# Softmax row sums inverted in a compact form through DRAM, in both attentions of a two-layer block

### Which function is being tuned?

```python
# layer 0: 16 heads of 64; the last 4 context tokens form a second, small attention
s = jnp.einsum('bhid,bhjd->bhij', q, k) * SCALE      # 2048 x 1597 scores per head
p = jax.nn.softmax(s, axis=-1)
o = jnp.einsum('bhij,bhjd->bhid', p, v)
...
x = x + (out + out_ipa) @ Wo + bo + lora
h = jnp.square(jax.nn.relu(layernorm(x) @ W_fc.T)); y = h @ W_proj.T
# 5 steps of a spiking recurrence over y, averaged, added to x
...
# layer 1: 16 heads of 16 over all 1601 context tokens, then a two-matrix network
attn = jax.nn.softmax(scores, axis=-1)
out = jnp.einsum('bhnm,bmhd->bnhd', attn, v)
x = x + relu(out @ W1 + b1) @ W2 + b2
# then a feed-forward part with 16-bit fake quantisation
```

### Which lines change?

Row sums (one row per head) are written from SBUF to a DRAM buffer, read back with the 512 queries on 128 partitions (`compact`), inverted there by VectorE, written to DRAM, and read back with each row broadcast over its head's partitions (`recip`); GpSimd multiplies, in both attentions. SyncE issues these transfers between its prefetches of the next group. In the first attention the spread by TensorE and its copy by ScalarE stay; in the second the transposes, the spread and its copy go. The join of the first attention moves from the end of a block to behind look 3 of the next; the reciprocal stands behind look 20 (first attention) or look 10 (second). The first looks of an attention wait for the loads of head 0 alone. In the first feed-forward part, the transposes and queries of the block before come behind `contract`.

```diff
-    TAIL_AT = {8: "spread"} if own_sum else {4: "sums", 12: "spread"}
-    INVERT_AT = 3
+    TAIL_AT = {8: "spread"} if own_sum else {}
+    JOIN_AT, INVERT_AT = 3, 20 if own_sum else 10
+    APPLY_AFTER = 4
...
+        def apply(pool, n):
+            pool.wait_ge(recip_in, n * (16 * hp) + 16 * hp)
+            pool.wait_ge(out_copied, n + 2)
+            cols = bass.ds(n * BLK, BLK)
+            nc.gpsimd.tensor_tensor(attn[:, cols], attn[:, cols] if own_sum else outs[:], recip[:], ALU.mult).then_inc(attn_done, 1)
...
-                with pool.Fori(0, N) as n:
+                for k in range(ADDS[0]):
+                    add_chunk(pool, nc.gpsimd, 0, k, 0)
+                with pool.Fori(0, N - 1) as n:
                     for k in range(ADDS[0]):
-                        add_chunk(pool, nc.gpsimd, 0, k, n)
+                        add_chunk(pool, nc.gpsimd, 0, k, n + 1)
+                        if k == APPLY_AFTER:
+                            apply(pool, n)
+                apply(pool, N - 1)
...
+            def fetch_sums(n):
+                if own_sum:
+                    sp.wait_ge(spread_copied, n + 2)
+                else:
+                    sp.wait_ge(out_copied, n + 2)
+                sp.dma_start(rows[0], (spread_sums if own_sum else outs)[0:P:width, :]).then_inc(sums_out, 16)
+                sp.wait_ge(sums_out, n * 16 + 48)
+                sp.dma_start(compact[:], rows[0].rearrange("j (p k) -> p j k", k=TPB)).then_inc(compact_in, 16)
+
+            def spread_inverse(n):
+                sp.wait_ge(inverted, n + 1)
+                sp.dma_start(rows[1].rearrange("j (p k) -> p j k", k=TPB), inverse[:]).then_inc(inverse_out, 16)
+                sp.wait_ge(inverse_out, n * 16 + 16)
+                sp.wait_ge(attn_done, n + 2)
+                for j in range(hp):
+                    sp.dma_start(recip[width * j:width * (j + 1), :], rows[1, j].partition_broadcast(width)).then_inc(recip_in, 16)
...
+            FETCH_AFTER, SPREAD_AFTER = (1, 4) if own_sum else (0, 2)
+            PER_BLOCK = -(-loads // (BLOCKS - 1))
...
-                    for d, copy in enumerate(group_copies(i * 2 + 2 + par, par)):
-                        sp.wait_ge(values_done, i * (2 * BLOCKS * KCH) + (BLOCKS * (par + 1) + 1) * KCH + PACED * d)
-                        start(sp, [copy], stacked[par])
+                    nexts = list(enumerate(group_copies(i * 2 + 2 + par, par)))
+                    for b in range(BLOCKS):
+                        n = i * (2 * BLOCKS) + BLOCKS * (par + 1) + b
+                        for k in range(PER_BLOCK):
+                            for d, copy in nexts[PER_BLOCK * b + k:PER_BLOCK * b + k + 1]:
+                                sp.wait_ge(values_done, i * (2 * BLOCKS * KCH) + (BLOCKS * (par + 1) + 1) * KCH + PACED * d)
+                                start(sp, [copy], stacked[par])
+                            if k == FETCH_AFTER:
+                                fetch_sums(n - 1)
+                            if k == SPREAD_AFTER:
+                                spread_inverse(n - 1)
...
             def invert(n):
-                dve.wait_ge(sums_turned, n + 1)
-                src = ps[:, bank_of("sums", 0), :].rearrange("p (q j r) -> p q j r", q=TPB, j=hp)[:, :, :, 0]
-                nc.vector.reciprocal(by_query[:], src).then_inc(recip_done, 1)
-
-            def normalise(n):
-                dve.wait_ge(spread_copied, n + 2)
-                nc.vector.reciprocal(recip[:], spread_sums[:]).then_inc(recip_done, 1)
-                dve.wait_ge(recip_done, n + 3)
-                dve.wait_ge(out_copied, n + 2)
-                cols = bass.ds(n * BLK, BLK)
-                nc.vector.tensor_tensor(attn[:, cols], attn[:, cols], recip[:], ALU.mult).then_inc(attn_done, 1)
+                dve.wait_ge(compact_in, n * 16 + 16)
+                nc.vector.reciprocal(inverse[:], compact[:]).then_inc(inverted, 1)
+
+            def join(n):
+                for a in range(ADDERS):
+                    dve.wait_ge(sums_added[a], n * ADDS[a] + 2 * ADDS[a])
+                nc.vector.tensor_tensor(sums[1][:], sums[0][:], sums[1][:], ALU.add).then_inc(sums_joined, 1)
...
                     reduce_look(k, n + 1)
-                    if not own_sum and k == INVERT_AT:
-                        invert(n)
+                    if last is not None and k == INVERT_AT:
+                        invert(last)
+                    if own_sum and last is not None and k == JOIN_AT:
+                        join(last)
...
-                if last is not None:
-                    normalise(last)
...
-                if own_sum:
-                    for a in range(ADDERS):
-                        dve.wait_ge(sums_added[a], n * ADDS[a] + 2 * ADDS[a])
-                    nc.vector.tensor_tensor(sums[1][:], sums[0][:], sums[1][:], ALU.add).then_inc(sums_joined, 1)
...
-            start(act, first_looks[1::2], looks_in)
+            for j in range(2):
+                start(act, first_looks[j][1::2], looks_in[j])
...
@@ def first_ffn
                 expand(b)
+                contract(b)
                 if b >= 1:
+                    turn_x(1, b - 1)
                     query(b - 1)
-                contract(b)
...
+        S.rows = dram("rows", (2, 4, BLK), F32)
```

More of the change, by code:

```diff
@@ L657, in _, with attention @@
             turn_probs(BLOCKS - 1)
-def attention(nc, mem, sem, name, hp, groups, passes, p1_rows, shift, scale, ring, attn, copies, next_loads=None):
+def attention(nc, mem, sem, name, hp, groups, passes, p1_rows, shift, scale, ring, attn, copies, rows, next_loads=None):
     ps = mem.ps
@@ L717, in last_on @@
     def last_on(bank, k, first):
-        return next((i for i in reversed(range(k)) if banks[i] == bank and not (first and items[i][0] in ("sums", "spread"))), None)
+        return next((i for i in reversed(range(k)) if banks[i] == bank and not (first and items[i][0] == "spread")), None)
     last_turn = NS - 1 if rounds == 1 else NS
@@ L734, in attention @@
     places[last_turn, 0] = [len(items) - 1]
-    spread_step = next(st for (st, _), ks in places.items() for k in ks if items[k][0] == "spread")
+    spread_step = next((st for (st, _), ks in places.items() for k in ks if items[k][0] == "spread"), None)
     turn_step = {items[k][1]: st + (where > 1) for (st, where), ks in places.items() for k in ks if items[k][0] == "turn"}
@@ L751, in attention @@
         shifts = sb("shifts", [P, hp * TPB], BF16)
-        spread_sums = sb("spread_sums", [P, BLK])
+        recip, compact, inverse = sb("recip", [P, BLK]), sb("compact", [P, hp, TPB]), sb("inverse", [P, hp, TPB])
         if own_sum:
-            sums, recip = [sb(f"sums{a}", [P, 2, BLK]) for a in range(ADDERS)], sb("recip", [P, BLK])
+            sums, spread_sums = [sb(f"sums{a}", [P, 2, BLK]) for a in range(ADDERS)], sb("spread_sums", [P, BLK])
         else:
-            outs, by_query = sb("outs", [P, BLK]), sb("by_query", [P, TPB, hp])
+            outs = sb("outs", [P, BLK])
         def s(n):
@@ L762, in attention @@
         prepared, ones_set = s("prepared"), s("ones_set")
-        looks_in, stacked = s("looks_in"), [s("stacked0"), s("stacked1")]
+        looks_in, stacked = [s("looks_in0"), s("looks_in1")], [s("stacked0"), s("stacked1")]
         look_ready, look_reduced, shifts_ready = s("look_ready"), s("look_reduced"), s("shifts_ready")
@@ L766, in attention @@
         scores_ready, probs_ready, values_done = s("scores_ready"), s("probs_ready"), s("values_done")
-        sums_added, sums_joined = [s("sums_added0"), s("sums_added1")], s("sums_joined")
+        if own_sum:
+            sums_added, sums_joined = [s("sums_added0"), s("sums_added1")], s("sums_joined")
+            spread_ready, spread_copied = s("spread_ready"), s("spread_copied")
         out_copied = s("out_copied")
-        spread_ready, spread_copied = s("spread_ready"), s("spread_copied")
-        recip_done, attn_done, sums_turned = s("recip_done"), s("attn_done"), s("sums_turned")
+        sums_out, compact_in, inverted = s("sums_out"), s("compact_in"), s("inverted")
+        inverse_out, recip_in, attn_done = s("inverse_out"), s("recip_in"), s("attn_done")
         block = ctx.enter_context(nc.Block())
@@ L793, in group_copies @@
             looks, rest = copies(qst, kst, vst, g, par, TOK)
-            return looks + rest
+            return [pair for head in looks for pair in head] + rest
         first_looks, first_rest = copies(qst, kst, vst, 0, 0, BLK)
@@ L823, in _ @@
                 with pool.Fori(0, N) as n:
-                    pool.wait_ge(spread_copied, n + 2)
-                    nc.gpsimd.tensor_tensor(attn[:, bass.ds(n * BLK, BLK)], outs[:], spread_sums[:], ALU.mult).then_inc(attn_done, 1)
+                    apply(pool, n)
             if own_sum:
@@ L832, in _ @@
                 pool.sem_inc(sums_added[0], ADDS[0])
-                with pool.Fori(0, N) as n:
+                pool.sem_inc(attn_done, 2)
+                for k in range(ADDS[0]):
```

(89 more changed lines are left out.)

### Where does the old version spend its time?

How to read it: one execution, slowest core, us unless ns; L and a number is a source line. 1 busy time by engine, 2 the same in 40 slices (tenths; PEclk the granted TensorE clock), 3 DMA queues, 4 the chain that set the end, 5 groups by cost and what they waited for, 6 DMA issues and landing times. The chain is left out here.

```text
span 2534.1 us, 54851 instructions
## 1 busy us (share of the span) xinstructions
PE 2268.5 (90%) x19968; PEld 1181.1 (47%) x19968; DVE 1936.1 (76%) x3327; ACT 1157.4 (46%) x1330; POOL 604.6 (24%) x319
## 2 busy tenths in 40 slices
PE   7997999999999999999989974899999999998936
PEld 4464444444444444444447742344444444445415
DVE  5624789888888888988863764789888899855394
ACT  2112344444444444444431121277776777731492
POOL 0001344444444444444431122000000000040000
PEclk9989899999999999999999997699999999999978
DMA  5421401111111101010010002700101100010000
GB/s 181 170 88 46 84 1 31 29 31 29 27 32 28 32 24 35 23 36 1 1 38 1 13 13 45 115 2 2 39 23 22 40 3 2 2 38 1 1 0 33
DMA packets 59308, 86.26 MB, mean 34 GB/s; under 512 B 8860, under 2 KB 41986, under 8 KB 59108
## 3 DMA queue, kind: packets, MB, share of 16 engines
q1 hardware_dynamic: 50710, 74.95, 10.8%
q10 hardware_dynamic: 8398, 8.25, 1.9%
HBM read 46.50 MB, written 24.09 MB: 28 GB/s over the span
## 5 line engine op out<-in xcount | busy, mean ns | idle before, releaser
L1014 DVE TENSOR_REDUCE a_peaks<-ps 128x1 f32<-128x400 f32 (+1 forms) x2144 | 1107.4, 568 | 188.7 <-PE ps L880 169.7
L1103 ACT ACTIVATE a_probs<-ps 128x1024 f32<-128x1024 f32 x802 | 798.9, 1022 | 648.9 <-PE ps L921 565.7
L880 PE MATMUL ps<-a_kst,a_qst 96*32 96x401 bf16 (+1 forms) x6464 | 750.6, 349 | 104.5 <-DVE a_peaks L1014 60.5
L921 PE MATMUL ps<-a_qst,a_kst 97*32 97x512 bf16 (+2 forms) x6352 | 774.7, 386 | 4.4 <-ACT a_qst L1085 0.8
L934 PE MATMUL ps<-a_probs,a_vst 128*64 128x512 f32 (+2 forms) x3328 | 672.5, 600 | 0.0
L880 PEld LDWEIGHTS ps<-a_kst,a_qst 96*32 96x32 bf16 (+1 forms) x6464 | 263.9, 101 | 533.8 <-DVE a_peaks L1014 311.8
L921 PEld LDWEIGHTS ps<-a_qst,a_kst 97*32 97x32 bf16 (+2 forms) x6352 | 298.3, 104 | 245.2 <-issue 73.1
L790 POOL TENSOR_TENSOR a_sums<-a_sums,a_probs 128x1024 f32<-128x1024 f32 x128 | 314.7, 2459 | 246.0 <-ACT a_probs L1103 246.0
L934 PEld LDWEIGHTS ps<-a_probs,a_vst 128*64 128x64 f32 (+2 forms) x3328 | 190.0, 125 | 88.9 <-issue 39.6
L790 DVE TENSOR_TENSOR a_sums<-a_sums,a_probs 128x1024 f32<-128x1024 f32 x128 | 189.2, 1478 | 0.8 <-ACT a_probs L1103 0.8
L825 POOL TENSOR_TENSOR attn<-a_outs,a_spread_sums 128x512 f32 x16 | 20.5, 1280 | 632.9 <-ACT a_spread_sums L1113 632.9
(11 more groups left out here) (248 smaller groups left out, 1935.8 us busy)
## 6 DMA issues: line engine op xcount, KB each, us to landing
a_qst<-qs_attn SPq DMA_DIRECT2D x44, 256.0 KB
a_vst<-values SPq DMA_DIRECT2D x40, 192.0 KB
a_kst<-keys SPq DMA_DIRECT2D x36, 200.0 KB
keys<-ks SPq DMA_DIRECT2D x8, 800.0 KB, 3.4
values<-vs SPq DMA_DIRECT2D x12, 512.0 KB, 2.7
a_qst<-queries SPq DMA_DIRECT2D x18, 256.0 KB
values<-vc SPq DMA_DIRECT2D x12, 256.0 KB, 2.0
queries<-f_qc SPq DMA_DIRECT2D x24, 128.0 KB, 2.0
```

The source lines that it names most:

```text
L880: ins = nc.tensor.matmul(ps[m0:m0 + narrow, bank, 0:PIECE], qst[0:p1_rows, par, j, 0, query:query + narrow], kst[0:p1_rows, par, j, 0, at: ...
L921: ins = nc.tensor.matmul(ps[m0:m1, S_BANKS + 2 * (st % 2) + q, :], kst[0:rows, par, j, stack, c * P + m0:c * P + m1], qst[0:rows, par, j, ...
L1014: nc.vector.tensor_reduce(peaks[:, j * TPB + t, quarter:quarter + 1], ps[:, bank, 0:PIECE], AX.X, ALU.max).then_inc(look_reduced, 1)
L1103: nc.scalar.activation(probs[0:k, st % ring], ps[0:k, S_BANKS + 2 * (st % 2):S_BANKS + 2 * (st % 2) + 2, :], ACT.Exp, scale=scale).then_in ...
```

### How fast was the old version?

| | |
|---|---|
| time, median of 3 | 2536.74 us (2531.6 to 2537.33) |
| profiled execution, own time | 2536.2 us |
| its span in the profile | 2534.1 us |
| TensorE busy (granted clock 0.944) | 2268.5 us, 90% |
| VectorE busy | 1936.1 us, 76% |
| ScalarE busy | 1157.4 us, 46% |
| GpSimd busy | 604.6 us, 24% |
| 400 to 800 us (first attention) | TensorE 373.32, VectorE 352.48, GpSimd 187.00 us; clock 0.98 |
| 1600 to 2000 us (second attention) | TensorE 388.73, VectorE 355.75, ScalarE 276.85 us; clock 0.95 |

### Faster or slower?

Run time went down by 3.6%.

The changed kernel took 2442.94 us (median of 4, 2440.19 to 2447.55) against 2535.74 us for the kernel before on the same chip: ratio 0.9638, 95% interval 0.9618 to 0.9658. The profiled execution took 2440.19 us, with a span of 2438.0 us.

The account below looks back on a forecast made before the run. TensorE was taken to bound the first attention, held up by VectorE once per block, and VectorE to pace the second. Terms -54 - 10 + 14 - 11 = -61 us gave 2476 us, range 2443 to 2512 us.

Parts of the forecast that it names:

- The wait per block: First attention: TensorE's wait of 1.75 us at each block's end nearly all goes, 31 x 1.75 = 54 us gained.
- The clock: First attention: the forecast had no clock term; it counted each block's wait as its own length, 1.75 us.
- the reordered feed-forward part: First feed-forward part: its new order of work gives back 4 us, an estimate by eye.
- What takes the wait away: First attention: 4.0 us per block leave VectorE, and the join moves among the looks, where two other banks cover it.
- The second attention: Second attention: VectorE sets the pace; TensorE loses 1.8 us of work per block, and 10 us are gained.
- The rival with slow transfers: Small transfers queue behind prefetches, two 8.4 us trips; 126 us added, near 2602 us; chance of slower by over 0.3%: 0.05.
- The exposed chain: After each attention's last block, four transfers in a row replace shorter on-chip work: 7 us each, 14 us added together.
- The first looks of an attention: Start of the attentions: head-by-head waits for the first looks give back about 7 us, by eye.

### Why the forecast had the direction, and too small a gain

The kernel gained 92.8 us where 61 were forecast; the time lies at the lower edge of the range (2443 to 2512 us), and the forecast gain was a third too small.

The main cause of the measured outcome is that TensorE no longer waits for VectorE's first look of a block in the first attention, since the division and the join no longer stand ahead of that look in VectorE's queue. That stage went from 1002.0 to 923.5 us, 78.6 of the 96 us between the two profiled spans. Two parts make up 76 of them. The wait itself was 53.6 us over 31 blocks and is 2.3 us now. And behind 15 of the 31 waits the granted clock had fallen to 0.50, which made those blocks 33.2 us long instead of 31.6: 25 us, read from the trace and not isolated by a run that kept the wait and took the fall away.

**The wait per block.** The forecast took 1.75 us from each of 31 blocks, 54 us, and said that nearly all of it would go. 51.3 us went: this term was right.

**The clock.** This is the step that failed: the sum counted a wait as its own length. Every 1.93 us of standing could also cost 1.7 us of half-speed work behind it, and the 25 us that this makes are most of the 32 us that the forecast lacks; the reordered feed-forward part below is another 9. The sign was in the trace before, as blocks of two lengths in a stage where all do the same work. The Trainium skill, "TensorE: Matmul & The Clock Gate", section "What's actually happening", puts it so: "the default state is throttled, and activity releases the throttle." The trace agrees for the 15 long blocks: 2.4 GHz until the wait, 1.2 GHz behind it. Why 12 other blocks with the same wait of 1.93 us kept 2.4 GHz stays open.

**What takes the wait away.** The forecast named the 4.0 us of division that leave VectorE, and of the join only that other banks would cover it. The runs show that the place of the join in VectorE's queue weighs as much. With the division left on VectorE and the join alone moved, the kernel took 2460.9 us and the stage lost 55.2 us. With the division off VectorE and the join left at the block's end it took 2507.2 us and the stage lost 16.7 us. Together they bring 78.6. The reason: the multiply that VectorE no longer does stands in GpSimd's queue ahead of the last additions, for 2.26 us, and the join must wait for those additions. With that multiply put behind the additions, and the join still at the end, the kernel took 2453.5 us and the stage lost 66.2 us. So taking the division off VectorE was worth most of the gain by itself, but only with the multiply behind those additions. As the kernel was changed, with the multiply ahead of them, it paid little without the join's new place; that GpSimd's multiply would hold up the join the forecast did not say.

**The second attention.** Forecast 10 us, measured 10.1, in part by luck. The 14 usual blocks went from 37.6 to about 37.1 us, 6.9 us together, and one longer block from 43.9 to 40.7; in four further runs with the same second attention this block took 40.6 to 42.1 us. TensorE lost 1.8 us of work per block by the forecast's own figure and a block became 0.5 us shorter, which fits the view that VectorE sets the pace there; no run isolates it. VectorE's wait for the last values did not shrink (28.0 and 28.5 us over 15 blocks), against the forecast's words, and the compact sums made no block wait but the last (3.7 us).

**The rival with slow transfers.** The forecast's way to a slower kernel was that the small transfers queue behind the prefetches, at 8.4 us for each of two trips. Two of the small transfers landed in 1.7 and 2.1 us beside the prefetches, and in the second attention VectorE waited for the compact sums in the last block alone; the 8.4 us had been read at the start of the second attention, where all its first loads are issued together.

**The exposed chain.** The four transfers behind the last block were forecast at 7 us for each attention; these stretches grew by 5.9 and 7.1 us. With the division left on VectorE the first of them was 9.1 us long, as in the kernel before (9.0).

**The rest.** The first looks of an attention now wait for the loads of head 0 alone, forecast at 7 us by eye. The three stretches that this can shorten lost 10.4 us (3.4, 4.9 and 2.1). The 3.4 us at the first attention are not shown to come of it: that stretch took 300.0 to 304.9 us in the changed kernel and four further runs with the same start, and 303.4 before. From the second attention's first load to its first look it took 11.5 us in all five against 16.4 before. No run put the old waits back. The reordered feed-forward part was forecast at 4 us by eye and lost 12.9. With its old order alone put back the kernel took 2453.2 us and the stretch 259.0 us again (259.2 before), so the order made it. Which wait in that part ended was not isolated. The part behind the second attention's network is 3.0 us longer in the profiled execution; executions of the changed kernel spread over 7.4 us, and the cause stays open.

### What carries over to other kernels?

For a queue that feeds the bounding engine, ask when it reaches the operation that this engine waits for, and see what stands ahead of it there that itself waits for a third engine. When work moves to a helper engine, look at what comes behind it in that helper's queue: here 2.26 us of multiply in front of the last additions, with its waits for the broadcast in six blocks, cost the stage 49.5 us as long as the join stood at the block's end. A short stop of TensorE is priced with its clock: blocks of one stage that fall into two lengths are a sign to read the granted clock behind the stop.

### What did the runs show of the hardware?

VectorE and GpSimd hold each other up, and which of them pays depends on who starts first. VectorE's 128x1024 addition takes 1.22 us; begun 1.2 us before GpSimd's additions ended it took 2.31 us (before). In the changed kernel GpSimd's 128x512 multiply, begun 0.12 us after that addition, took 2.26 us in place of the 1.28 us that the same shape takes in the second attention, and VectorE's addition took 1.25. The Trainium skill, "SBUF — State Buffer", section "Who interferes with whom", names a port pair that the two share under an exclusive lock, also for a VectorE tensor_tensor with both inputs in SBUF; the trace agrees, since the delays of 1.09 and 0.98 us are about what the other's operation had left.

TensorE's clock fell from 2.4 to 1.2 GHz behind 15 of the 27 waits of 1.93 us in the kernel before. It fell behind none of the usual waits in the three variants of the first attention: 1.51 us with the join at the block's end, 0.66 us with the division on VectorE, 0.45 us with the join at the end and the multiply behind GpSimd's additions. In the first of these it fell behind five of six waits of 2.77 to 3.44 us; the one of 3.44 us left it at 2.4 GHz.

A round trip of the row sums through DRAM (two transfers of 4 KB) took 3.3 us behind the last block, from the first issue at 1227.43 to the reciprocal at 1230.72 us, where the reciprocal of the spread sums had taken 3.34 us on VectorE.
